# Second FFN: expert weights as the standing operand of the gate and up products, gates moved to the output rows, six row buffers

### What is the reference?

```python
# layer 1 FFN, per expert e; t = 1024 tokens, D = 128, I = 512
vals, idx = top_k(gates[:, e], 128)          # the expert's 128 tokens and their gates
xe = xf[idx]                                 # [128, 128]
h  = gelu(xe @ Wg[e].T) * (xe @ Wu[e].T)     # [128, 512]
y  = y.at[idx].add(vals[:, None] * (h @ Wd[e].T))
# plus a shared FFN on all tokens
```

### What does the change do?

Gate and up products swap their operands: each 128x128 block of weights stands, the 128 turned token rows move. The hidden tile so comes out with the hidden dimension on partitions, and the four transposes, ScalarE's copy and two semaphore steps are gone. The gate can no longer be applied there (a token is now a column), so VectorE multiplies it in where it copied the output rows. Gelu waits for the gate product alone, under a semaphore of its own; the down product reads `hh` directly and alternates between banks 6 and 7. There are six row buffers, and the gather of expert e+4 is issued ahead of the scatter of expert e, once expert e's rows are turned. The weights' ring and the layout of the weights in DRAM stay.

```diff
@@ -38,6 +38,7 @@
 F3_I = 352
 F3_UNIT = 2 * F3_I + 3 * 128
 BLOCKS = 15
+XGR = 6
 WMAX = 3 * 512
 
 
@@ -174,7 +175,7 @@
 
         xgT = sb("xgT", [P, 2, P])
         eo = sb("eo", [P, 3, P])
-        xgr = sb("xgr", [P, 4, D + 16])
+        xgr = sb("xgr", [P, XGR, D + 16])
         sl_i = sb("sl_i", [P, 3, P], I32)
         num_i = sb("num_i", [P, 24], I32)
         tok_p1 = sb("tok_p1", [P, 1])
@@ -501,7 +502,7 @@
                 pool.wait_ge(S("idx"), 2)
 
                 def gather(e):
-                    pool.indirect_dma_start(xgr[:, e % 4, :], None, rowd, bass.IndirectOffsetOnAxis(idx[:, e:e + 1], 0)
+                    pool.indirect_dma_start(xgr[:, e % XGR, :], None, rowd, bass.IndirectOffsetOnAxis(idx[:, e:e + 1], 0)
                                             ).then_inc(S(f"gathered{e % 4}"), 16)
 
                 def scatter_add(e):
@@ -515,9 +516,10 @@
                     gather(e)
                 pool.wait_ge(S("x_stored"), 16)
                 for e in range(16):
+                    if e + 4 < 16:
+                        pool.wait_ge(S("x_T"), 8 + e + 1)
+                        gather(e + 4)
                     scatter_add(e)
-                    if e + 4 < 16:
-                        gather(e + 4)
 
             for layer in range(4):
                 if layer == 2:
@@ -1180,13 +1182,13 @@
                 def turn_hidden(b):
                     pe.wait_ge(S("x_h"), 48 + b + 1)
                     if b:
-                        pe.wait_ge(S("x_hTc"), 16 + b)
+                        pe.wait_ge(S("x_hTc"), b)
                     for m in range(3):
                         mm = pe.transpose(bank[6][:, m * P:(m + 1) * P], h3[:, b % 2, m * P:(m + 1) * P], ident[:, :])
                     mm.then_inc(S("x_hT"), 1)
 
                 def down(b):
-                    pe.wait_ge(S("x_hTc"), 16 + b + 1)
+                    pe.wait_ge(S("x_hTc"), b + 1)
                     if b:
                         pe.wait_ge(S("eo"), 36 + b)
                     for m in range(3):
@@ -1261,33 +1263,30 @@
                 def turn_in(e):
                     pe.wait_ge(S(f"gathered{e % 4}"), 16 * (3 - e % 2) + 16 * (e // 4 + 1))
                     pe.wait_ge(S("x_Tc"), 8 + e)
-                    pe.transpose(bank[4][:, 0:P], xgr[:, e % 4, 0:D], ident[:, :]).then_inc(S("x_T"), 1)
+                    pe.transpose(bank[4][:, 0:P], xgr[:, e % XGR, 0:D], ident[:, :]).then_inc(S("x_T"), 1)
 
                 def up_x(e):
                     pe.wait_ge(S(f"w_in{e % 4}"), 16 * (LOADS[1][e % 4] + e // 4 + 1))
                     pe.wait_ge(S("x_Tc"), 8 + e + 1)
                     if e >= 2:
                         pe.wait_ge(S("x_sg"), e - 1)
-                    pe.matmul(bank[e % 2][:, :], xgT[:, e % 2, :], wring[:, e % 4, 0:512], start=True, stop=True)
+                    for m in range(4):
+                        mm = pe.matmul(bank[e % 2][:, m * P:(m + 1) * P], wring[:, e % 4, m * P:(m + 1) * P], xgT[:, e % 2, :],
+                                       start=True, stop=True)
+                    mm.then_inc(S("x_gate"), 1)
                     if e >= 2:
                         pe.wait_ge(S("x_h"), 32 + e - 1)
-                    pe.matmul(bank[2 + e % 2][:, :], xgT[:, e % 2, :], wring[:, e % 4, 512:1024], start=True, stop=True
-                              ).then_inc(S("x_up"), 1)
-
-                def turn_hidden(e):
+                    for m in range(4):
+                        mm = pe.matmul(bank[2 + e % 2][:, m * P:(m + 1) * P], wring[:, e % 4, 512 + m * P:512 + (m + 1) * P], xgT[:, e % 2, :],
+                                       start=True, stop=True)
+                    mm.then_inc(S("x_up"), 1)
+
+                def down_x(e):
                     pe.wait_ge(S("x_h"), 32 + e + 1)
                     if e >= 2:
-                        pe.wait_ge(S("x_hTc"), e - 1)
+                        pe.wait_ge(S("eo"), 20 + e - 1)
                     for m in range(4):
-                        mm = pe.transpose(bank[5 + e % 2][:, m * P:(m + 1) * P], hh[:, e % 2, m * P:(m + 1) * P], ident[:, :])
-                    mm.then_inc(S("x_hT"), 1)
-
-                def down_x(e):
-                    pe.wait_ge(S("x_hTc"), e + 1)
-                    if e:
-                        pe.wait_ge(S("eo"), 20 + e)
-                    for m in range(4):
-                        mm = pe.matmul(bank[7][:, 0:D], hh[:, 2 + e % 2, m * P:(m + 1) * P],
+                        mm = pe.matmul(bank[6 + e % 2][:, 0:D], hh[:, e % 2, m * P:(m + 1) * P],
                                        wring[:, e % 4, 1024 + m * P:1024 + (m + 1) * P], start=(m == 0), stop=(m == 3))
                     mm.then_inc(S("x_down"), 1)
 
@@ -1295,7 +1294,6 @@
                 up_x(0)
                 turn_in(1)
                 for e in range(16):
-                    turn_hidden(e)
                     if e + 1 < 16:
                         up_x(e + 1)
                     if e + 2 < 16:
@@ -1585,22 +1583,15 @@
                     copy(xgT[:, e % 2, :], bank[4][:, 0:P]).then_inc(S("x_Tc"), 1)
 
                 def gelu(e):
-                    act.wait_ge(S("x_up"), 32 + e + 1)
+                    act.wait_ge(S("x_gate"), e + 1)
                     if e >= 2:
                         act.wait_ge(S("x_h"), 32 + e - 1)
                     act.activation(sg[:, e % 2, :], bank[e % 2][:, :], ACT.Gelu).then_inc(S("x_sg"), 1)
-
-                def turned_hidden(e):
-                    act.wait_ge(S("x_hT"), e + 1)
-                    if e >= 2:
-                        act.wait_ge(S("x_down"), 32 + e - 1)
-                    copy(hh[:, 2 + e % 2, :], bank[5 + e % 2][:, :]).then_inc(S("x_hTc"), 1)
 
                 turned_in(0)
                 gelu(0)
                 turned_in(1)
                 for e in range(16):
-                    turned_hidden(e)
                     if e + 1 < 16:
                         gelu(e + 1)
                     if e + 2 < 16:
@@ -1626,7 +1617,7 @@
                     act.activation(sg[:, b % 2, 0:F3_I], bank[2 + b % 2][:, 0:F3_I], ACT.Silu).then_inc(S("x_sg"), 1)
 
                 def turned_hidden(b):
-                    act.wait_ge(S("x_hT"), 16 + b + 1)
+                    act.wait_ge(S("x_hT"), b + 1)
                     if b >= 2:
                         act.wait_ge(S("x_down"), 48 + b - 1)
                     copy(hT3[:, b % 2, :], bank[6][:, 0:3 * P]).then_inc(S("x_hTc"), 1)
@@ -2255,16 +2246,17 @@
             def experts1():
                 def hidden(e):
                     dve.wait_ge(S("x_sg"), e + 1)
+                    dve.wait_ge(S("x_up"), 32 + e + 1)
                     if e >= 2:
-                        dve.wait_ge(S("x_hT"), e - 1)
-                    dve.scalar_tensor_tensor(out=hh[:, e % 2, :], in0=bank[2 + e % 2][:, :], scalar=xgr[:, e % 4, D + e:D + e + 1],
-                                             in1=sg[:, e % 2, :], op0=ALU.mult, op1=ALU.mult).then_inc(S("x_h"), 1)
+                        dve.wait_ge(S("x_down"), 32 + e - 1)
+                    dve.tensor_tensor(hh[:, e % 2, :], bank[2 + e % 2][:, :], sg[:, e % 2, :], ALU.mult).then_inc(S("x_h"), 1)
 
                 def finish(e):
                     dve.wait_ge(S("x_down"), 32 + e + 1)
                     if e >= 3:
                         dve.wait_ge(S(f"sent{(e - 3) % 2}"), 160 + 16 * ((e - 3) // 2 + 1))
-                    dve.tensor_copy(eo[:, e % 3, :], bank[7][:, 0:D]).then_inc(S("eo"), 1)
+                    dve.tensor_scalar(eo[:, e % 3, :], bank[6 + e % 2][:, 0:D], xgr[:, e % XGR, D + e:D + e + 1], None, ALU.mult
+                                      ).then_inc(S("eo"), 1)
 
                 add_shared1()
                 hidden(0)
@@ -2286,7 +2278,7 @@
                 def hidden(b):
                     dve.wait_ge(S("x_sg"), 16 + b + 1)
                     if b >= 2:
-                        dve.wait_ge(S("x_hT"), 16 + b - 1)
+                        dve.wait_ge(S("x_hT"), b - 1)
                     dve.tensor_tensor(h3[:, b % 2, 0:F3_I], bank[4 + b % 2][:, 0:F3_I], sg[:, b % 2, 0:F3_I], ALU.mult
                                       ).then_inc(S("x_h"), 1)
 
```

### Where does the old version spend its time?

One profiled execution on the slowest core, in us unless ns is written; L12 is line 12 of the kernel. 1 busy time (PEld: TensorE's weight loads), 2 busy tenths in 40 slices (PEclk: granted clock), 3 DMA queues, 4 the chain that ended last, 5 costly groups with the idle time before them and its releaser, 6 DMA issues.

```text
span 619.9 us, 7674 instructions
## 1 busy us (share of the span) xinstructions
PE 481.0 (78%) x2712; PEld 296.1 (48%) x2724; DVE 306.3 (49%) x782; ACT 182.6 (29%) x375; POOL 151.3 (24%) x173
## 2 busy tenths in 40 slices
PE   5898774699488868665887888859999778765884
PEld 2677463377245535242445554425333256542662
DVE  4896767023254673775122224665344689560221
ACT  2553352144214211100233336402111234311341
POOL 5100100676510001001165641010000133305632
PEclk9997799599989986888699999986999999966998
DMA  7700200255310001001278831011010400022210
GB/s 218 268 1 1 68 4 1 41 152 176 112 36 1 1 0 35 5 1 49 103 204 227 238 61 53 1 59 50 13 38 26 178 2 2 7 62 76 58 29 1
DMA packets 26103, 41.22 MB, mean 66 GB/s; under 512 B 7188, under 2 KB 18845, under 8 KB 25938
## 3 DMA queue, kind: packets, MB, share of 16 engines
q1 hardware_dynamic: 20482, 33.17, 16.1%
q0 software_dynamic: 5296, 7.17, 6.0%
q10 hardware_dynamic: 288, 0.39, 0.2%
HBM read 33.80 MB, written 7.63 MB: 67 GB/s over the span
## 4 chain that ended last, share of the span: by engine, by line
PE 44%; DVE 26%; issue 14%; ACT 5%; DMA 5%; POOL 4%; POOLq 0%; SPq 0%; another core or an unknown queue 0%; DVEq 0%; ACTq 0%
PE bank L1053 3%; PE bank L1099 3%; PE bank L1061 3%; DMA xgr<-rows,idx 3%; PE bank L1095 3%; DVE ind L2170 3%; PE bank L1007 3%; PE bank L1103 2%; DVE PT L1897 2%; PE bank L989 2%; PE bank L792 2%; DVE mx L1807 2%; DVE rden L1821 2%; DVE lg L1810 2%; PE bank L1271 2%
## 5 line engine op out<-in xcount | busy, mean ns | idle before, releaser
L459 POOL TENSOR_TENSOR rstd<-ve,neghalf 128x4 f32<-128x4 f32 (+1 forms) x11 | 15.0, 1367 | 243.1 <-DVE ve L1696 149.1
L1007 PE MATMUL bank<-zero_bf 128*128 128x512 bf16 x128 | 40.0, 460 | 17.6 <-issue 8.9
L2260 DVE SCALAR_TENSOR_TENSOR PT<-bank,xgr,sg 128x512 f32<-128x512 f32 x16 | 12.0, 751 | 53.3 <-ACT sg L1591 53.3
L1334 ACT ACTIVATE PT<-bank 128x512 f32<-128x512 f32 (+1 forms) x52 | 28.6, 579 | 31.6 <-PE bank L1282 21.3
L698 PE MATMUL bank<-A,xaT 128*128 128x512 f32 x64 | 30.6, 600 | 2.7 <-ACT xaT L1334 2.7
L1007 PEld LDWEIGHTS bank<-zero_bf 128*128 128x128 bf16 x139 | 15.1, 115 | 36.7 <-issue 20.5
L504 POOL DMA_INDIRECT xgr<-rows,idx x16 | 15.7, 983 | 54.5 <-DVE idx L2095 49.9
L2290 DVE TENSOR_TENSOR PT<-bank,sg 128x352 f32<-128x352 f32 x15 | 7.9, 525 | 41.4 <-ACT sg L1626 41.4
L482 POOL DMA_INDIRECT A<-rows,from_row x15 | 14.4, 962 | 48.0 <-DVE from_row L2081 43.7
L2213 DVE TENSOR_TENSOR PT<-bank,sg 128x512 f32<-128x512 f32 x16 | 11.1, 692 | 29.0 <-ACT sg L1540 29.0
L1432 ACT ACTIVATE pr<-lg 128x1024 f32<-128x1024 f32 x16 | 16.9, 1057 | 28.2 <-DVE lg L1810 28.2
(11 more groups left out here) (409 smaller groups left out, 1133.9 us busy)
## 6 DMA issues: line engine op xcount, KB each, us to landing
wbig<-in_fw SPq DMA_DIRECT2D x16, 768.0 KB, 4.9
wbig<-in_fw SPq DMA_DIRECT2D x8, 544.0 KB, 5.5
wbig<-in_fw SPq DMA_DIRECT2D x8, 512.0 KB, 4.1
wbig<-in_aw SPq DMA_DIRECT2D x1, 2048.0 KB, 9.8
rows<-xn SPq DMA_DIRECT2D x3, 512.0 KB, 3.5
wbig<-in_fw SPq DMA_DIRECT2D x8, 192.0 KB, 2.4
choices<-rowpad SPq DMA_DIRECT2D x1, 1024.0 KB, 14.8
lg<-choices SPq DMA_DIRECT2D x2, 512.0 KB, 5.1
```

What stands on the lines that cost most here:

```text
L1007: pe.matmul(bank[free][:, :], zero_bf[:, 0:P], zero_bf[:, :], start=True, stop=True)
L1334: return act.activation(dst, src, ACT.Copy)
```

### How long did it take before?

| | before |
|---|---|
| median of 3 runs | 622.19 us (619.85 to 622.98) |
| profiled execution | 621.68 us, span 619.9 us |
| TensorE busy / weight loads | 481.0 us (78%) / 296.1 us (48%) |
| VectorE, ScalarE, GpSimd busy | 306.3, 182.6, 151.3 us |
| mean DMA rate over the span | 66 GB/s |
| second FFN, first product to last scatter's issue | 296.1 to 366.4 us |
| granted TensorE clock there | 0.50 at 295 to 305 us, 1.00 after |

### What happened to the run time?

Run time went down by 2.3%.

| | before | after |
|---|---|---|
| median of 10 runs | 621.98 us | 606.63 us (605.03 to 609.82) |
| ratio | | 0.9765 (0.9739 to 0.9792) |
| profiled execution, span | 621.68 us, 619.9 us | 605.93 us, 603.8 us |
| last index instruction (its start) to the first expert's output rows (start of VectorE's instruction) | 17.21 us | 14.25 us |
| first to last output rows, 15 intervals | 59.00 us | 45.17 us |

The change made the kernel 2.35% faster, by 15.4 us of the medians; the range forecast ended at 609.5 us. In the two traces the stage gives 2.96 + 13.83 = 16.8 us. What differs outside it is of the size by which such parts differ from one execution to another: the indices were ready 2.14 us later in the trace after, and 1.45 us less went behind the stage, where the eight traces of this document range from 251.8 to 254.9 us.

The account below looks back on a forecast made before the run. With the loop opened, the prediction took the engines' work per expert as the limit, 3.5 us; savings of 2 us (six experts), 5.5 us (eight before them) and 1 us (first expert) made 8.5 us: 613.7 us, range 609.5 to 618.5.

Parts of the forecast that it names:

- The loop of waits through the transposes bounds a steady expert, 3.85 us: Second FFN, kernel before: transposes, gate and up products, gelu and VectorE's product form one loop, 3.85 us with hand-overs.
- The gathers land too late, 10.8 us of waits; issued earlier they save 0.7 us for each of eight experts, 5.5 us: Second FFN, first eight experts, at about 4.2 us: gathers issued a scatter earlier save 0.7 us each, 5.5 us.
- 3.5 us an expert, from three floors of 3.2, 3.2 and 3.4 us: Second FFN after the change: TensorE 3.2, GpSimd 3.2, DMA 3.4 us per expert disturb each other, so 3.5 us.
- TensorE's floor: TensorE's work per expert: about 2.93 us for down, gate and up products plus 0.3 for the row transpose, 3.2 us.
- GpSimd's floor: GpSimd's time per expert: 2.57 us of issues and about 0.6 us between them, 3.2 us.
- The DMA floor of 3.4 us: DMA queues' time per expert in the second FFN: 0.89 of 3.85 us, 3.4 us.
- The allowance for disturbance: Second FFN: three floors so close disturb each other, so 3.5 us per expert was taken, above the highest floor, 3.4.
- The first expert, at half clock, gives 1 us: Start of the second FFN: the first expert, run at half clock, saves 1 us.
- Earlier gathers collide with the weight loads and the pace stays at 3.9: Rival, second FFN: DMA queues already full, pace 3.9 us or more, dearer gate and up products; 622.5 us (within 0.5%: 0.09).

### Why the direction was right and the size was not

The main cause of the 15.4 us: TensorE no longer waits for gelu, VectorE's product, the transposes and the copy inside one loop, and the rows are there when it comes for them. The time from one expert's output rows to the next went from 3.93 to 3.01 us on the mean of 15 intervals, 13.8 us; ahead of the first output rows another 3.0 us went.

**"The loop of waits through the transposes bounds a steady expert, 3.85 us": right.** With the six buffers and the early gathers alone, every expert but the last took 3.84 to 3.86 us and the kernel 618.80 us, ratio 0.9945. With gelu also let go at the gate product, and nothing else of the change, a steady expert took 3.27 us, TensorE was full, and the kernel took 612.91 us, ratio 0.9824. So about two thirds of the gain need no change of operand; the swap then takes TensorE's own work from 3.27 to 2.79 us. The swap can open the loop as well: the whole change but the early gelu took 610.07 us, ratio 0.9806.

**"The gathers land too late, 10.8 us of waits; issued earlier they save 0.7 us for each of eight experts, 5.5 us": wrong as a term of its own.** The 10.8 us are idle time of the weight loads, part of it under running products; the products themselves waited 4.4 us, and the eight intervals stood 2.8 us above the loop's 3.85 us each. Alone, buffers and early gathers gave 2.4 us in the stage, since the loop behind them stayed at 3.85 us; the rest of the 5.5 us had to come from opening the loop. They are a condition for that: with all of the change but four buffers and late gathers the kernel took 620.89 us, ratio 0.9984, no difference from before. Gathers then came so late that TensorE stood for up to 4 us and went on at a granted clock of 0.50. The two halves alone give 0.55% and 0.16% (the second within its interval of nothing); together 2.35%.

**"3.5 us an expert, from three floors of 3.2, 3.2 and 3.4 us": the step that failed.** The floors were TensorE's, GpSimd's and the DMA queues' time for one expert, with an allowance on top because they lie so close. Measured: fourteen intervals took 43.9 us, 3.14 on the mean, where the prediction had 49. Three things in it:

- TensorE's floor was 2.79 us, not 3.2. The price of the down product, 0.98 us, was taken from the sum of overlapping weight loads; in the timeline of the changed kernel the instruction behind such a group starts 0.89 to 0.90 us after it. The row transpose costs 0.11 us between its neighbours, not the 0.3 of its own duration.
- GpSimd's floor was right, 3.17 us, but it holds only for the experts with a gather behind them. The first four experts' rows are already there, so TensorE can run ahead of GpSimd, and behind the last gather it is free. The DMA floor of 3.4 us was the highest and did not bind: with half the weight bytes ten experts took 31.0 in place of 31.2 us. It was also somewhat high, since in the changed kernel the queues moved 291 GB/s at a share of 1.00 over ten us, where 247 GB/s at 0.89, which the prediction scaled, comes to 278; and it does not hold for the last four experts, behind which nothing is loaded into the ring's slots for this stage.
- The allowance for disturbance on top of the highest floor was not needed.

**"The first expert, at half clock, gives 1 us": the term was right, and a second one was missing.** It gave 3.0 us. The swap without the early gelu gave 1.0 us there (17.21 to 16.22 us), with the clock still low as long as before. With the early gelu on top the granted clock rose from 0.50 to 1.00 11.3 us behind the last index instruction in place of 15.2 us, and the other 2.0 us came. What takes TensorE 3.8 us at the half clock takes it 1.9 us at the full one (an estimate from the two traces), so nearly all of this is the clock. What set the moment of the rise was not isolated: TensorE's pause behind the first expert's products, 0.46 in place of 0.73 us, is the difference that the traces show ahead of it.

**The last expert: a term left out.** It gave another 1.45 us (2.68 to 1.23 us), because transposes and copy no longer stand between VectorE's product and the down product; with the early gelu but transposes and copy still in, the last interval took 2.51 us.

The sum: 8.5 us forecast, + 5.1 for the pace of fourteen intervals, + 2.0 for the start, + 1.45 for the last expert = 17, against 16.8 us in the traces.

**"Earlier gathers collide with the weight loads and the pace stays at 3.9": did not happen**, although the DMA share went to 1.00. What stayed open is how the last 4.9 us above TensorE's own 40.3 us divide. Half the weight bytes took 2.0 us off the stage and half the scatters 2.5 us; GpSimd's pace explains the first ten experts, and for the last five GpSimd's pace and the landing of the gathers both have a part.

### What carries over to other kernels?

When a loop of waits bounds a stage, price it by what remains once it is open, per engine and by the distance between starts of neighbouring groups, not by summed durations; and look for the one wait that can be loosened without rebuilding (here gelu at the gate product, with the rows in time, gave about two thirds, and the swap with gelu still late gave most as well). A prefetch and a faster consumer are worth little one by one and must be costed together: the prefetch alone meets the old loop, the consumer alone meets the late data. An idle time read from one instruction stream is not yet the time to be gained: the weight loads waited 10.8 us for gathers, the products 4.4 us, and early gathers alone gave 2.4 us. And where a stage begins at the low clock, look at when the clock rises as well as at what the work costs: here that was 2 of the 3 us gained at the start.

### What did the runs show of the hardware?

- A wait can cost twice. With all of the change but four buffers and late gathers, the granted clock fell to 0.50 while TensorE stood still for 4 us, and stayed there for 5.4 us of work, in which eight products took 1.92 us in place of 1.06. Work of 2.79 us took 5.39 us, on top of the wait; such intervals were 6.6 to 7.9 us long.
- The clock rose earlier where TensorE paused less: 11.3 to 11.8 us behind the last index instruction in the four kernels with a pause of 0.46 us behind the first expert's products, 15.1 to 15.4 us in the four with 0.72 to 1.26 us.
- In float32, four 128x128 blocks of standing weights with 128 moving columns cost 0.90 us, a single block with 512 moving columns 0.86 us: to swap the operands costs 4% in gate and up products (1.79 against 1.72 us) and spares the four transposes, 0.66 us where TensorE waits for them, 0.49 us where the next product follows without a pause.
- GpSimd is held 0.98 us by the issue of a gather of 128 rows and 1.59 us by that of an accumulating scatter, with 0.30 us behind each; 1.58 to 1.59 us for the scatter both with the DMA share at 0.72 and at 1.00. The Trainium skill, page "DMA: Bandwidth & Descriptors", section "SWDGE vs HWDGE vs iDMA", says that for DMAs issued from GpSimd software on that engine computes the descriptors. These runs fit that, since the issue times did not follow the load on the queues, but they do not show what the time is spent on.
